# Score products of two heads merged, and four blocks of work spread over steps, in a fused two-layer transformer kernel

**Trace summary.** The page is one execution under the profiler, slowest core; times in us unless marked ns, Lnnn a source line. Parts: engine busy times, 40 slices in busy tenths (PEclk is TensorE's granted clock), DMA queues, the critical chain, the costliest instruction groups (busy, mean ns, idle before and its releaser), DMA issues.

```text
span 937.2 us, 18986 instructions
## 1 busy us (share of the span) xinstructions
PE 762.3 (81%) x6872; PEld 473.7 (51%) x6872; DVE 648.1 (69%) x1539; ACT 517.7 (55%) x1095; POOL 378.5 (40%) x612
## 2 busy tenths in 40 slices
PE   1865899888888878777898985878889888878996
PEld 1643655454554545434565752545455445445664
DVE  8964666857768586644776668588887898877443
ACT  2556446556565654553444654666676766554553
POOL 7313123465353542224454562314324431354654
PEclk9978679999999998678998997988788987679998
DMA  9005234134040412000000175235314422000111
GB/s 255 3 1 101 45 102 74 43 77 74 2 74 3 74 40 35 1 3 1 1 1 1 33 115 117 56 62 87 55 34 88 73 46 29 1 1 16 30 29 44
DMA packets 64861, 45.18 MB, mean 48 GB/s; under 512 B 9600, under 2 KB 63456, under 8 KB 64768
## 3 DMA queue, kind: packets, MB, share of 16 engines
q1 hardware_dynamic: 64768, 43.97, 23.9%
HBM read 30.34 MB, written 13.43 MB: 47 GB/s over the span
## 4 chain that ended last, share of the span: by engine, by line
PE 41%; DVE 26%; issue 11%; ACT 9%; POOL 5%; SPq 1%; DMA 0%; POOLq 0%; DVEq 0%; ACTq 0%
PE bank L902 6%; DVE rden L1093 6%; PE bank L886 5%; PE bank L811 5%; DVE pr L1082 4%; POOL r L1675 4%; PE bank L1373 4%; PE bank L845 3%; PE bank L923 3%; PE bank L865 3%; DVE nd L1090 3%; DVE rown L1095 2%; PE bank L247 2%; PE bank L1388 2%; PE bank L183 1%
## 5 line engine op out<-in xcount | busy, mean ns | idle before, releaser
L886 PE MATMUL bank<-qs,ks 114*128 114x164 f16 (+1 forms) x1024 | 159.7, 260 | 29.3 <-ACT pr L978 18.0
L902 PE MATMUL bank<-pr,vp 82*32 82x164 f32 x2048 | 142.4, 356 | 12.7 <-ACT pr L981 12.4
L1056 DVE TENSOR_REDUCE mx<-bank 82x3 f32<-82x492 f32 (+1 forms) x192 | 113.3, 605 | 49.6 <-PE bank L845 48.6
L886 PEld LDWEIGHTS bank<-qs,ks 114*128 114x128 f16 (+1 forms) x1024 | 85.2, 106 | 103.5 <-ACT pr L978 32.2
L1082 DVE TENSOR_SCALAR pr<-bank 82x328 f32<-82x328 f32 x256 | 112.8, 487 | 34.1 <-PE bank L886 33.8
L978 ACT ACTIVATE pr<-bank 82x328 f32<-82x328 f32 x256 | 105.9, 436 | 50.1 <-PE bank L886 47.8
L1133 POOL TENSOR_TENSOR ol<-on,oh 128x164 f16<-128x164 f32 x64 | 31.8, 497 | 208.3 <-ACT oh L1015 208.3
L981 ACT ACTIVATE pr<-pr 82x1312 f32<-82x1312 f32 x64 | 82.9, 1295 | 40.3 <-DVE pr L1082 39.8
L845 PE MATMUL bank<-ks,qs 112*128 112x164 f16 x512 | 73.3, 253 | 20.7 <-DVE mx L1056 20.3
L1015 ACT ACTIVATE oh<-on 128x164 f16<-128x164 f32 x64 | 21.7, 339 | 101.3 <-DVE on L1099 100.9
L1093 DVE RECIPROCAL rden<-nd 128x164 f32<-128x164 f32 x64 | 75.4, 1178 | 2.2
(11 more groups left out here) (227 smaller groups left out, 1625.1 us busy)
## 6 DMA issues: line engine op xcount, KB each, us to landing
qs<-bounce SPq DMA_DIRECT2D x112, 82.0 KB, 3.2
ks<-bounce SPq DMA_DIRECT2D x112, 82.0 KB, 4.1
bounce<-qkh SPq DMA_DIRECT2D x32, 164.0 KB, 2.4
bounce<-qkl SPq DMA_DIRECT2D x32, 164.0 KB, 2.8
out<-r SPq DMA_DIRECT2D x8, 320.0 KB
r<-in_txt SPq DMA_DIRECT2D x4, 512.0 KB, 10.3
r<-in_L_ffn_w SPq DMA_DIRECT2D x2, 1024.0 KB, 7.5
xs<-in_x SPq DMA_DIRECT2D x3, 576.0 KB, 7.5
```

The source lines that it names most:

```text
L886: m = pe.matmul(self.expb[g % self.ER][:, kt * S:(kt + 1) * S], ks_flat[par][0:self.KX, k0:k0 + P], qs[par][hh][0:self.KX, c * JJ + jj, bb ...
L902: m = pe.matmul(self.avb[c][32 * jj:32 * jj + 32, hh * S:(hh + 1) * S], vp[par][:, bb, kt, c * JJ + jj, hh, :], pr[:, t % PR, jj, kt * S:( ...
L1056: v.tensor_reduce(mx[:, bb, qt, 8 * hh + p0:8 * hh + p0 + n], self.maxb[u % 2][0:SH, 0:n * S].rearrange("p (h k) -> p h k", h=n), AX.X, AL ...
```

**Old kernel.**

- median of 3 runs: 938.27 us (933.66 to 939.71)
- profiled execution, its time: 938.95 us
- profiled execution, its span: 937.2 us
- mean granted TensorE clock: 0.887
- busy PE / PEld: 762.3 us (81%) / 473.7 us (51%)
- busy DVE / ACT / POOL: 648.1 (69%) / 517.7 (55%) / 378.5 (40%) us

**Computes.**

```python
# first attention: q and k are normalised per head
logits = jnp.einsum('bhsd,bhtd->bhst', q, k) / math.sqrt(Dh)
att = jax.nn.softmax(logits, axis=-1)
out = jnp.einsum('bhst,bhtd->bhsd', att, v)
h = h + out @ w_proj
...
# second attention
scores = jnp.einsum('bhqd,bhkd->bhqk', Q, K) * (Hd ** (-0.5) * 0.5)
attn = jax.nn.softmax(jnp.clip(scores, -10.0, 10.0), axis=-1)
out = jnp.einsum('bhqk,bhkd->bhqd', attn, V)
h = h + 0.1 * (out @ Wo.T + bo)
```

**Modification.** A step in both attentions now takes both heads' queries (164 columns each) against one block of keys, in one product of 328 columns, where it took one head's queries against two blocks of keys in two products. The query buffers of the two halves become neighbours in one buffer for that. What a bank holds is (head, query) by one key block, and the products with the values follow that order. In both attentions the four groups of queries and keys are made in four different steps (the first: steps 0 to 3; the second: 1, 10, 18, 25, where the casts go to 4, 13, 21, 28 and GpSimd's order follows). In the second attention the normalise chain is cut after the reciprocal, and its rest is done one step later. The turning of the last layer's weights moves from steps 18 and 24 to 20 and 29.

```diff
         wpro = [sb(f"wpro{i}", [P, KD, D], F16) for i in range(2)]
 
         PAD = P - SH
-        qs_flat = [[sb(f"qs{i}{h}", [P, H // 2 * T + PAD], F16) for h in range(2)] for i in range(2)]
+        qs_all = [sb(f"qs{i}", [P, H * T + PAD], F16) for i in range(2)]
+        qs_flat = [[q[:, 0:H // 2 * T + PAD], q[:, H // 2 * T:H * T + PAD]] for q in qs_all]
+        qs_pair = [q[:, 0:H * T].rearrange("p (h n t) -> p h n t", h=2, t=T) for q in qs_all]
         ks_flat = [sb(f"ks{i}", [P, H // 2 * T + PAD], F16) for i in range(2)]
         qs = [[q[:, 0:H // 2 * T].rearrange("p (n t) -> p n t", t=T) for q in pair] for pair in qs_flat]
         ks = [k[:, 0:H // 2 * T].rearrange("p (n t) -> p n t", t=T) for k in ks_flat]
...
             def scores(self, pe, i, g, bank_free=None):
                 s, par = self.s, i % 2
                 t, jj = g // 4, g % 4
-                bb, c, hh = t // 4, t // 2 % 2, t % 2
+                bb, c, kt = t // 4, t // 2 % 2, t % 2
                 if g % H == 0:
                     if self.first:
                         pe.wait_ge(s["mrow"], 64 * (2 * i + bb + 1))
...
                     pe.wait_ge(*bank_free)
                 if NS * i + g >= self.ER:
                     pe.wait_ge(s["ex" if self.first else "cl"], NS * i + g - self.ER + 1)
-                for kt in range(2):
-                    k0 = (c * JJ + jj) * T + bb * S + kt * SH
-                    m = pe.matmul(self.expb[g % self.ER][:, kt * S:(kt + 1) * S], ks_flat[par][0:self.KX, k0:k0 + P],
-                                  qs[par][hh][0:self.KX, c * JJ + jj, bb * S:(bb + 1) * S], start=True, stop=True)
-                m.then_inc(s["sc"], 1)
-
-            def weighted(self, pe, i, t, kt, bank_free=None):
+                k0 = (c * JJ + jj) * T + bb * S + kt * SH
+                pe.matmul(self.expb[g % self.ER][:, 0:T].rearrange("p (h q) -> p h q", h=2), ks_flat[par][0:self.KX, k0:k0 + P],
+                          qs_pair[par][0:self.KX, :, c * JJ + jj, bb * S:(bb + 1) * S], start=True, stop=True).then_inc(s["sc"], 1)
+
+            def weighted(self, pe, i, t, hh, bank_free=None):
                 s, par = self.s, i % 2
-                bb, c, hh = t // 4, t // 2 % 2, t % 2
-                if kt == 0:
+                bb, c, kt = t // 4, t // 2 % 2, t % 2
+                if hh == 0:
                     pe.wait_ge(s["ex"], NS * i + 4 * t + 4 if self.first else 8 * i + t + 1)
                     if t % 4 == 0:
                         pe.wait_ge(s["vp"], 4 * i + 2 * bb + 2)
                     if bank_free:
                         pe.wait_ge(*bank_free)
-                    if hh == 0 and 4 * i + 2 * bb + c - 1 > 0:
+                    if kt == 0 and 4 * i + 2 * bb + c - 1 > 0:
                         pe.wait_ge(s["nd"], 4 * i + 2 * bb + c - 1)
                 for jj in range(JJ):
                     m = pe.matmul(self.avb[c][32 * jj:32 * jj + 32, hh * S:(hh + 1) * S], vp[par][:, bb, kt, c * JJ + jj, hh, :],
-                                  pr[:, t % PR, jj, kt * S:(kt + 1) * S], start=(hh == 0 and kt == 0), stop=(kt == 1),
+                                  pr[:, t % PR, jj, hh * S:(hh + 1) * S], start=(hh == 0 and kt == 0), stop=(kt == 1),
                                   skip_group_check=True)
-                if kt == 1:
+                if hh == 1:
                     m.then_inc(s["av"], 1)
 
             def weighted_at(self, pe, i, g, bank_free=None):
...
                                        scalar=half_lo[:, 0:1], in1=far[:, c, :, :], op0=ALU.mult, op1=ALU.add).then_inc(s["nd"], 1)
                 v.wait_ge(s["nd"], 4 * i + n + 1)
                 v.reciprocal(rden[:, c, :], nd[:, c, 1, :]).then_inc(s["rd"], 1)
+
+            def divide(self, v, i, n):
+                s = self.s
+                bb, c = n // 2, n % 2
                 v.wait_ge(s["rd"], 4 * i + n + 1)
                 v.stream_shuffle(rown[:, c, :], rden[:, c, :], [(x + DH) % 32 for x in range(32)]).then_inc(s["rown"], 1)
                 v.wait_ge(s["rown"], 4 * i + n + 1)
...
             def when(self, i):
 
                 if self.first:
-                    return dict(QK=0, HIGH=23, VAL=7)
-                return dict(QK=1, HIGH=5, VAL=6) if i else dict(QK=20, HIGH=24, VAL=26)
+                    return dict(QK=(0, 1, 2, 3), HIGH=(23, 24, 25, 26), VAL=7)
+                if i == 0:
+                    return dict(QK=(20, 20, 20, 20), HIGH=(24, 25, 26, 27), VAL=26)
+                return dict(QK=(1, 10, 18, 25), HIGH=(4, 13, 21, 28), VAL=6)
 
             def pe_step(self, pe, i, g, score_free=None, sum_free=None):
                 a, b, l = i + 2, i + 1, i - 1
...
                     self.maxima(pe, 0, 3 * UPS // 4 + g)
                 if self.first and g == 6:
                     self.turn_maxima(pe, i, 1)
-                if has_a and g == w["QK"]:
-                    for k in range(4):
+                for k in range(4):
+                    if has_a and g == w["QK"][k]:
                         self.qk(pe, a, k)
                 if has_b and w["VAL"] <= g < w["VAL"] + 4:
                     self.values(pe, b, (g - w["VAL"]) // 2, (g - w["VAL"]) % 2)
...
                     self.far_halves(act, l, 3)
                 if g in (11 + self.LAG, 19 + self.LAG, 27 + self.LAG):
                     self.far_halves(act, i, (g - 11 - self.LAG) // 8)
-                if has_a and g == w["QK"]:
-                    for k in range(4):
+                for k in range(4):
+                    if has_a and g == w["QK"][k]:
                         self.copy_qk(act, a, k)
                 if i and g == 5 + self.LAG:
                     self.high_out(act, l, 3)
...
                     self.ln.act_hi(act, i - 2)
                 if not self.first and i and g in (12, 13):
                     self.update1(act, l, g - 12)
-                if has_a and g - w["HIGH"] in range(4):
-                    self.high_qk(act, a, g - w["HIGH"])
+                if has_a and g in w["HIGH"]:
+                    self.high_qk(act, a, w["HIGH"].index(g))
 
             def dve_step(self, v, i, g):
                 a, b, l = i + 2, i + 1, i - 1
...
                     self.copy_maxima(v, i, 1)
                 if i and g == 4 + self.LAG:
                     self.normalise(v, l, 3)
+                    if self.first:
+                        self.divide(v, l, 3)
+                if i and not self.first and g == 5 + self.LAG:
+                    self.divide(v, l, 3)
                 if i and g in (13, 14):
                     self.update(v, l, g - 13)
                 if g in (12 + self.LAG, 20 + self.LAG, 28 + self.LAG):
                     self.normalise(v, i, (g - 12 - self.LAG) // 8)
+                    if self.first or g == 31:
+                        self.divide(v, i, (g - 12 - self.LAG) // 8)
+                if not self.first and g in (13 + self.LAG, 21 + self.LAG):
+                    self.divide(v, i, (g - 13 - self.LAG) // 8)
                 if self.first and has_b and g == 19:
                     self.split_maxima(v, b, 0)
                 if i and g == self.MEAN + 1:
...
             def pool_tile(self, p, i):
                 a, l = i + 2, i - 1
                 has_a = a < NT
-                if self.first and has_a:
+                if not self.first:
+                    self.pool_tile2(p, i)
+                    return
+                if has_a:
                     for k in range(4):
                         self.squares(p, a, k)
-                if not self.first and has_a:
-                    self.low_qk(p, a)
                 if i:
                     self.low_out(p, l, 3)
-                if self.first and has_a:
+                if has_a:
                     self.q_root(p, a)
                 if i >= 2:
                     self.ln.pool_lo(p, i - 2)
                 self.low_out(p, i, 0)
                 self.low_out(p, i, 1)
-                if self.first and has_a:
+                if has_a:
                     self.low_qk(p, a)
                 if i:
                     self.ln.steps(p, l)
+                self.low_out(p, i, 2)
+
+            def pool_tile2(self, p, i):
+                a, l = i + 2, i - 1
+                has_a = a < NT
+                if has_a:
+                    self.low_qk(p, a, range(0, 1))
+                self.low_out(p, l, 3)
+                if i >= 2:
+                    self.ln.pool_lo(p, i - 2)
+                if has_a:
+                    self.low_qk(p, a, range(1, 2))
+                self.low_out(p, i, 0)
+                if has_a:
+                    self.low_qk(p, a, range(2, 3))
+                self.low_out(p, i, 1)
+                if has_a:
+                    self.low_qk(p, a, range(3, 4))
+                self.ln.steps(p, l)
                 self.low_out(p, i, 2)
 
             def sp_tile(self, sp, i):
...
```

(12 more changed lines are left out.)

**After the run.** Run time went down by 1.3%.

The changed kernel takes 926.82 us (924.94 to 928.98, 4 runs), the kernel before 938.99 us (933.66 to 943.12, 4 runs): ratio 0.987, 95% interval 0.9842 to 0.9899. That is 12 us faster, inside the range that was predicted, and half of the 24 us of the sum. The profiled execution took 925.71 us, with a span of 924.0 us and a mean granted TensorE clock of 0.897.

A forecast was written before the change was run, and what follows sets the result against it. No engine was taken as always busy: in-order steps pass scores and weights between engines, so a long block on one starves the others. Terms 5 + 10 + 2 + 7 = 24 us gave 914 us, 8 in 10 between 897 and 934.

The forecast's parts named there:

- the range that was predicted: Whole kernel: 897 to 934 us, 8 times in 10, around a forecast of 914 us.
- the 24 us of the sum: Whole kernel: predicted gain, 5 (merged product) + 10 (second attention's spreading) + 2 (cut chain) + 7 us (first attention's spreading).
- Second attention's spreading, 10 us predicted: Second attention: VectorE starves some 3.4 us in each of five tiles, 17 us; spread groups still delay steps, so 10 us.
- The 226 ns a product: Second attention: time per product in the 5.42 us TensorE block, against 155 ns in the first attention.
- the two terms for this attention: Second attention: 10 us from spreading queries and keys, 2 us from cutting the normalise chain.
- The cut chain, 2 us predicted: Second attention's normalise chain: cutting after the 1.19 us reciprocal lets a clip in earlier, but adds no capacity; 2 us.
- The merged product, 5 us predicted: Score products, 512 steps: same columns streamed, half the weight loads gone, mostly hidden already; 5 us where the load shows.
- The first attention's spreading, 7 us predicted: First attention: six tiles lose about 1.2 us each to a 0.44 us copy and the starved exponential behind it; 7 us.
- The strongest rival that the prediction named: Second attention: low TensorE clock for longer, late groups delay transfers; 3 us more in five tiles, 953 us; slower: chance 0.08.

**Why the prediction was right in direction and wrong in size.**

**The main cause of the gain is that in the second attention the four groups of queries and keys no longer stand in one block: spread over four steps (with the casts, GpSimd's order and the weight turns that go with it) and nothing else changed, the kernel took 930.49 us, 7.8 us under the 938.25 us of the kernel before.** The block, 24 products, held TensorE for up to 5.42 us and left VectorE without scores for up to 3.34 us. With the cut of the normalise chain as well the kernel took 927.72 us (ratio 0.9885, interval 0.985 to 0.9919), as fast as the whole change at 926.82 us (0.987, 0.9842 to 0.9899) within what the runs resolve. The second attention went from 244.3 us to 231.1, and that is the whole gain: the first attention went from 300.6 us to 302.0.

**By which path the block cost its time is shown only in part, for two things changed when it went.** VectorE waited less for scores: 33.8 us before, 25.5 with the spreading alone, 19.9 in the whole change. And TensorE was granted a higher clock from 580 to 815 us: 0.81, 0.86 and 0.91. Stretches (us, busy time and instructions of PE, PEld, DVE, ACT, POOL, then the granted clock, DMA share and GB/s), the kernel before, then the whole change:

```profile
...
580.00:815.00 235.00, 198.24 (x1907) 113.85 (x1908) 188.71 (x428) 149.00 (x261) 75.75 (x139) 0.81 0.32 53
...
```

```profile
...
580.00:815.00 235.00, 190.61 (x1787) 94.99 (x1791) 200.19 (x459) 154.64 (x273) 79.23 (x145) 0.91 0.32 53
...
```

By these rows some 89 us of the 235 ran at 1.2 GHz before and some 42 after. In the first attention a fall of some 7 us cost 1.0 to 1.2 us (below); at that price the 47 us less would be worth 7 to 8 of the 13 us, which is an estimate. Like is compared with like in one tile (from the fourth shuffle of the fourth tile to that of the fifth; VectorE shuffles four times a tile): it took 31.13 us before and 31.15 with the spreading alone, both at a granted clock of 0.95, and 30.0 in the whole change at 0.94. At like mean clocks of a whole run the spreading alone gained less than its 7.8 us, too: 935.93 us at 0.891 and 931.93 at 0.896, where the kernel before took 937.48 to 938.08 at 0.891 and 935.18 to 936.56 at 0.896. On the other side, with the cut alone the clock in the second attention was 0.84 and the stage no shorter. No run held the clock fixed, so how the gain splits stays open.

**Second attention's spreading, 10 us predicted, 6.3 us measured in that stage: the block was rightly named, the size too large, and the rising clock not foreseen.** The sum took 3.4 us of waiting behind the block in each of five tiles, 17 us. That was the longest of five waits in the trace: 1.97, 2.95, 2.68, 3.34 and 1.97 us, 12.9 in all. The 226 ns a product that the prediction read from the longest block came with a granted clock of 0.63 in it; blocks at full clock took 1.84 us for 12 products, 153 ns each, as the first attention's (155 ns). Spread, the clips waited 25.5 us for scores instead of 33.8. That the two terms for this attention, 10 us and 2 us for the cut, come near the 13.2 us that it gained is in part luck: the spreading gave less, the cut more, and the rest came with the merged product and the clock. Part of the gain turned into a new wait: the third group now stands at step 18, where its bank still holds the mean that VectorE has to subtract. TensorE's timeline after:

```profile
...
654.78 0.73 PE L813 MATMUL bank<-xh,wqkv 128*128 128x328 f16 x4 [1.56 <-DVE ln_xc L196]
...
```

That is 1.56 us in this tile, and 7.9 us by the rows of those products in the whole stage. How much of it costs time was not tried.

**The cut chain, 2 us predicted "but adds no capacity": the reason was wrong.** It does free VectorE, some 0.3 us in the chain looked at, because a clip fills the time in which the shuffle would wait for the reciprocal. With TensorE's block still there the freed time became waiting (the clips' wait rose from 33.8 to 36.8 us, and the kernel took 938.24 us, no change); with the block gone the second attention was about 4 us shorter with the cut than without (233.6 and 238.0 us, one trace each). The parts of this change don't add: the second attention became 6.3, 0 and 0 us shorter by spreading, cut and merged product alone, and 13.2 us by all together. That the block, while it stood, hid what the others give is the likely reason; the higher clock of the kernels without it is another.

**The merged product, 5 us predicted "for the places where the load shows": wrong, and nothing by itself in the median.** Alone it measured 939.81 us (ratio 0.9987, 0.9951 to 1.0023). Two of the ten executions took 929.56 and 929.88 us at mean clocks of 0.905 and 0.903; what made their clock higher is open. The chain of waits shows 0.14 to 0.15 us for a pair and for the merged product alike. Where two steps' scores follow one another, TensorE's timeline shows the same, first the kernel before (four products), then the change (two):

```profile
...
710.52 0.45 PE L886 MATMUL bank<-qs,ks 128*128 128x164 f16 x4
710.90 0.49 PE L902 MATMUL bank<-pr,vp 82*32 82x164 f32 x8
...
```

```profile
...
656.27 0.45 PE L887 MATMUL bank<-qs,ks 128*128 128x328 f16 x2
656.66 0.49 PE L902 MATMUL bank<-pr,vp 82*32 82x164 f32 x8
...
```

0.38 us and 0.39 us to the next operation. The Trainium skill, "TensorE: Matmul & The Clock Gate", section "The mechanism", says in its list of what overlaps that a weight load runs beside products in flight only when it goes to another row group; a pair here uses all 128 rows for both loads (98 ns each, the median) and still takes 0.15 us, where 2 x 164 columns at 2.4 GHz are 0.137 us, so the trace disagrees with that item (the same section also names a background weight buffer, which would fit). With the two other parts in place, 2.5 us of the second attention went with the merged product, at a clock that rose from 0.87 to 0.91. The first attention was about 3 us longer in both traces that have the merged product without that attention's spreading (303.6 and 303.5 us against 300.3 to 301.0 in four traces without both). Of those 3 us, 2.5 and 1.4 are a longer wait for one tile's keys to land; why they land later, and whether the merged product is the cause, is not shown.

**The first attention's spreading, 7 us predicted, next to nothing left of it: this term failed, and with the merged product's 5 us it is what the sum had too much.** The sum took 1.2 us in each of six tiles. The mechanism is real: alone it made that attention 5.2 us shorter in its trace, but with 0.9 us in each of four tiles, 3.6 us (about 3 us of the 5.2 come after 345 us, at a higher clock than before's, and were not traced to it; a longer wait for one tile's keys, 1.2 us against 0.2, took 1.0 us back). And alone it made the kernel only 2 us faster in the median (936.23 us, ratio 0.9974, 0.9952 to 0.9996), at a lower mean TensorE clock (0.884 against 0.890). In the whole change that attention was 1.5 us shorter with the spreading than without (302.0 and 303.5 us). What took the rest goes with low clock: from 205 to 265 us the granted clock was 0.89 in the whole change, 1.00 before and 1.00 in the whole change without this spreading. Two stretches of the whole change show the price by themselves: where the clock dipped, from the fourth shuffle of one tile to the third of the next took 33.5 and 33.4 us, and 32.3 us in the kernel before, so a stretch with a dip takes 1.0 to 1.2 us longer, more than the 0.9 us that the spreading gives in a tile. The runs say the same: at like mean clocks the whole change took 925.71 us (0.897) and 924.94 us (0.902) and, without this spreading, 933.29 us (0.898) and 929.92 us (0.901), 5 to 8 us more; but the clocks with the spreading lay lower (0.892 to 0.902 against 0.898 to 0.912), and in the medians, 926.82 and 930.12 us, 3 us are left, with intervals that overlap.

The strongest rival that the prediction named, a low clock for longer once the work is packed closer, did come in the first attention. In the second, where the prediction put it, it went the other way (0.81 before, 0.91 after).

The Trainium skill, "TensorE: Matmul & The Clock Gate", section "What's actually happening", says that the throttled state is the default and activity releases it. The fall looked at agrees, as it came soon after a stretch with 0.38 us of work in 2 us; but the kernel before kept its full clock after the same wait with 0.37 us, so what decides between the two stays open. The place of the dips rests on single traces.

**What to carry to other kernels.**

Look for the longest stretch in which one in-order engine does something other than the loop's own work, and compare it with the work that is buffered ahead of the next engine: up to 5.4 us of TensorE against four clips of 0.49 us stood here, and taking that block apart gave 7.8 us alone, more than any other part of the change. Price it by all its occurrences and not by the longest: the five waits behind it were 2.0 to 3.3 us. Time that is saved on an engine which waits for another shows up as a longer wait, so try a small saving again after the large wait is gone: with the cut chain the second attention was no shorter before that and 4 us shorter after. Read the granted clock beside the time in every stage, and compare kernels at like clocks as well as by their medians: here one dip to 1.2 GHz took back the 0.9 us saved in a tile of the first attention, and a higher clock in the second may be half of the gain.

**What the runs showed of the hardware that was not expected.**

The same 1.67 us wait of TensorE, at the same place of the same loop, is followed by 7 us at 1.2 GHz in one kernel and by full clock in another. Between runs of one kernel, time goes with the mean granted clock, though not strictly: the 27 runs of the kernel before go from 934.0 us at 0.898 to 943.06 us at 0.886, with 937.13 us at 0.898 among them. The groups of queries and keys and that clock go together: in the four kernels with the block the granted clock from 580 to 815 us was 0.81 to 0.84, in the four without it 0.86 to 0.91; why is open. And weight loads of 128 rows, 98 ns each, hide behind products of 164 columns: halving their number, with nothing else changed, took the busy time of the products from 159.7 to 159.0 us, and the kernel's median was no shorter (939.81 and 938.25 us).
